# ScalarE's squares of the next samples behind the pair evictions instead of in front of them

### Which function is being tuned?

```python
def reference(x, coords, ln_g, ln_b, wq, bq, wk, bk, wv, bv, wqp, bqp, wkp, bkp, wvp, bvp, wo, bo, pscale, W):
    frames = pad(x).reshape(256, 32, 512)
    h = einsum('bfh,kh->bfk', frames, dct_basis)
    # attention: 8 heads of 64, and 4 points of 3 coordinates per head
    y = layernorm(layernorm(h), ln_g, ln_b)
    q_s, k_s, v_s = y @ wq + bq, y @ wk + bk, y @ wv + bv      # split in heads
    q_p, k_p = y @ wqp + bqp, y @ wkp + bkp
    logits = q_s @ k_s.T / 8 - squared_distance(q_p, k_p) * pscale
    h = h + (softmax(logits) @ v_s) @ wo + bo
    # expert layer: the expert of a row is picked by its normalised channel 0
    z = layernorm(h)
    e = sum(z[..., 0:1] > BINS, axis=-1)                       # 0..7
    return h + z @ W[e]
```

### Which lines change?

In each of the first four steps of the pair loop on ScalarE, the eviction of the pair's result now comes first and the square of a tile of the next block after it. Nothing else is different: the same instructions run, with the same waits.

```diff
                         n = 2 * m + side
                         if first and n < CC:
                             folded_high(3 * CC + n)
+                        pair_features(i, m, side)
                         if nxt and n < T:
                             square(i + 1, n)
-                        pair_features(i, m, side)
                 if first:
```

### Where does the old version spend its time?

One profiled execution on the slowest core, in us unless ns is written; L12 is line 12 of the kernel. 1 busy time (PEld: TensorE's weight loads), 2 busy tenths in 40 slices (PEclk: granted clock), 3 DMA queues, 4 the chain that ended last, 5 costly groups with the idle time before them and its releaser, 6 DMA issues. The chain is left out here.

```text
span 1407.8 us, 31840 instructions
## 1 busy us (share of the span) xinstructions
PE 1303.7 (93%) x12062; PEld 1060.9 (75%) x12063; DVE 747.5 (53%) x1695; ACT 476.7 (34%) x821; POOL 445.7 (32%) x638
## 2 busy tenths in 40 slices
PE   3899999999999999999999999999998819999997
PEld 3687777778878787878788787878786707878776
DVE  5436463636464554537364645545370656656654
ACT  3342424242424334342524343342423421111111
POOL 3111313222332223132223322231321144565654
PEclk9799999999999999999999999999999959999999
DMA  9230615040413314040403133140103433444443
GB/s 208 53 52 10 62 28 69 19 65 30 52 45 37 57 25 80 9 74 22 60 30 52 46 35 58 24 78 11 45 23 90 144 106 111 151 153 161 154 148 96
DMA packets 52144, 97.50 MB, mean 69 GB/s; under 512 B 13886, under 2 KB 14270, under 8 KB 52106
## 3 DMA queue, kind: packets, MB, share of 16 engines
q1 hardware_dynamic: 34290, 60.18, 22.2%
q0 software_dynamic: 13712, 35.86, 8.2%
q10 hardware_dynamic: 4104, 0.93, 0.6%
HBM read 49.96 MB, written 35.82 MB: 61 GB/s over the span
## 5 line engine op out<-in xcount | busy, mean ns | idle before, releaser
L1176 PE MATMUL qk_out<-frames_t_high,wqk_high 128*128 128x512 f32 (+1 forms) x640 | 256.3, 401 | 12.1 <-ACT q_features L703 10.7
L1176 PE MATMUL qk_out<-frames_t_high,wqk_low 128*128 128x512 f32 (+1 forms) x640 | 252.9, 395 | 0.0
L1176 PE MATMUL qk_out<-frames_t_low,wqk_high 128*128 128x512 f32 (+1 forms) x640 | 252.3, 394 | 0.0
L1176 PE MATMUL row_out<-w_ffn_halves,z_t_high 128*128 x568 | 184.0, 405 | 5.4 <-DVE z_t_low L1124 1.9
L1176 PEld LDWEIGHTS qk_out<-frames_t_high,wqk_high 128*128 128x128 f32 (+1 forms) x640 | 117.3, 183 | 48.2 <-ACT q_features L703 16.7
L516 POOL TENSOR_TENSOR prob<-prob,prob_scale 128x256 f32<-128x256 f32 x64 | 39.6, 618 | 335.1 <-DVE prob_scale L936 335.1
L1176 PEld LDWEIGHTS qk_out<-frames_t_high,wqk_low 128*128 128x128 f32 (+1 forms) x640 | 117.3, 183 | 32.1
L1176 PEld LDWEIGHTS qk_out<-frames_t_low,wqk_high 128*128 128x128 f32 (+1 forms) x640 | 117.6, 184 | 30.4
L924 DVE TENSOR_REDUCE score_max<-scores 128x8 f32<-128x256 f32 x64 | 26.7, 417 | 205.2 <-PE scores L1293 191.1
L1176 PEld LDWEIGHTS row_out<-w_ffn_halves,z_t_high 128*128 128x128 f32 x568 | 103.0, 189 | 29.7 <-issue 10.8
L771 ACT ACTIVATE z_t_high<-transposed 128x512 fp32r<-128x512 f32 x71 | 42.5, 599 | 211.7 <-PE transposed L1427 211.7
(11 more groups left out here) (210 smaller groups left out, 2588.4 us busy)
## 6 DMA issues: line engine op xcount, KB each, us to landing
h_rows<-h SPq DMA_DIRECT2D x64, 257.5 KB, 2.6
samples<-in_x SPq DMA_DIRECT2D x64, 128.0 KB
w_ffn_halves<-in_L_ffn_W SPq DMA_DIRECT2D x8, 1024.0 KB, 7.5
samples<-in_x SPq DMA_DIRECT2D x64, 120.0 KB
q_features<-v SPq DMA_DIRECT2D x66, 96.0 KB
k_features<-v SPq DMA_DIRECT2D x66, 96.0 KB
gathered<-h_rows,index_now POOLq DMA_INDIRECT x71, 3.4
out<-result,index_now POOLq DMA_INDIRECT x71, 2.9
```

Source lines behind the costliest of these rows:

```text
L1176: last = pe.matmul(out_ap, w, m, start=start and n == 1, stop=stop and n == 3 * len(pairs), skip_group_check=not (start and stop))
```

### How fast was the old version?

| | |
|---|---|
| time, median of 3 runs | 1408.74 us (1407.9 to 1410.09) |
| profiled execution, its time | 1409.6 us |
| its span | 1407.8 us |
| TensorE matmuls busy | 1303.7 us (93%) |
| VectorE busy | 747.5 us (53%) |
| ScalarE busy | 476.7 us (34%) |
| GpSimd busy | 445.7 us (32%) |
| mean granted TensorE clock | 0.971 |
| DMA moved | 97.50 MB |

### What was predicted before the run?

The prediction took TensorE to bound the 16 blocks: 14 blocks times 1.05 us is 14.7 us off 1408.7, giving 1394.0, and with 0.5 us allowed for returning waits 1394.5 us, range 1392.0 to 1399.0.

### What happened to the run time?

Faster: a run takes 1.2% less time than it did.

The changed kernel took 1392.94 us (median of 4 runs, 1389.98 to 1395.35), beside 1409.41 us (4 runs, 1407.9 to 1413.4) for the kernel before. The measured ratio is 0.9878 with a 95% interval of 0.9847 to 0.9908: faster by 1.2%.

What follows compares the result with a forecast made beforehand.

Steps and rivals of the forecast that it cites:

- The stall and its size: First q pair of a block: TensorE waits for ScalarE's eviction queued behind a square; 1.05 us lost per block.
- The count: 14 blocks have the q eviction wait; block 0 has none, and the last block has no squares.
- No new wait: Later pair products: an eviction and a square take about 2.1 us of 2.78, so TensorE gets no new wait.
- What became later: Fourth square, scales and folding of next samples: 1.6 us later, hidden in GpSimd's 14.74 us of idle time.
- the counter-case of the prediction: VectorE or GpSimd chain ends last: 15 blocks each lose 1.6 us, gain 1.05; about 1417 us; slower by over 0.2%: 0.02.
- The forecast total: Whole kernel: 1394.5 us, from 1408.7 less 14.7 us, with 0.5 us allowed; faster by over 0.2% with chance 0.94.
- the allowance: 0.5 us added to the forecast time for small waits that come back elsewhere.
- The rival: Theory B of the experiments: each of four squares before an eviction costs 0.63 us on TensorE's path; no chance given.

### Why was the prediction right?

The main cause of the measured gain: in 14 blocks TensorE no longer waits for the first q eviction, which stood on ScalarE's in-order queue behind a square whose input VectorE had not centred yet. A steady block took 64.42 us before and 63.38 us after, and between the first and the last scores matmul 979.8 against 965.0 us, 14.8 us. With the square of the first tile alone moved behind the eviction the kernel took 1391.5 us (ratio 0.9861), and with the other three alone moved 1408.8 us (0.9997).

- **The stall and its size.** The prediction read 1.05 us lost per block from the starts of the matmuls: 1.17 us from one to the next instead of 0.23, and 0.11 us more in front of the one after. The block period fell by 1.04 us. The view of waits alone would have given 10.7 us (14 times 0.79), which is too little: the end of a matmul in the profile lies 0.39 us behind its start, while the next can start after 0.23, so the idle time listed leaves out a part of what is lost. Starts compared with starts give the loss.
- **The count.** 14 waits was right, though the one in block 1 was only 0.47 us. The first block has no such wait before the change: its first q eviction ended at 85.57 us, and TensorE, which makes six matmuls of folded weights between the products there, began the next q product at 87.03. The last block has no squares.
- **No new wait.** The prediction said that an eviction and a square together take about 2.1 us of the 2.78 us of a product, so that the later evictions stay on time. After the change ScalarE is idle for 0.58 us before the k eviction and starts it 0.42 us after the start of the product's last matmul, and TensorE has no wait on ScalarE at the pair products.
- **What became later.** The prediction let the fourth square, and with it the next samples' scales on GpSimd, come 1.6 us later, hidden in 14.74 us of GpSimd's idle time. They did shift, and GpSimd's idle time after the folding went from 14.74 to 11.96 us. The shift was 1.74 us; the rest of the 2.78 us is that the scores, and with them the work that GpSimd waits for, now come 1.04 us sooner. So the counter-case of the prediction, in which the later folding becomes the last to end in every block and the kernel takes about 1417 us, did not occur.
- **The forecast total.** It was 1394.5 us (range 1392.0 to 1399.0): 14 blocks times 1.05 us, less 0.5 us for waits that might come back. 1392.94 was measured. The sum of 14.7 us met 14.8 in the profiled stretch of the blocks, and that it met it to 0.1 is in part chance: the twelve even intervals gained 12.70 us, the two before them only 1.58, and the ends of the stretch some 0.5 that the sum did not have. No wait came back that would have used the allowance. The measured difference of the medians, 16.5 us, is larger than the 14.2 forecast, and that of the profiled spans is 19.6. For the profiled pair the rest is mostly not the change's: 3.7 us had arisen before the first instruction whose order changed (79.40 against 83.08 us), in a set-up that ran with a granted clock of 0.83 and 0.75 instead of 0.76 and 0.67. Two kernels with the first square still in front of the eviction, one with the other three moved behind and one with two squares in front, are as slow as before or slower, and yet reached the same instruction at 79.58 and 78.68 us: an early start does not go with the change. The set-up, in which that instruction came between 78.68 and 83.08 us, can move a time by more than the 2.3 us by which the forecast gain was short, so that the time fell that near to the forecast is partly luck.

The rival, that ScalarE's work in front of an eviction is what costs, fails in two more kernels. With ScalarE's order of before, and VectorE centring each tile right behind its mean, the square stood in front and the kernel took 1394.9 us (ratio 0.9882) with the same 63.38 us per block: ScalarE waited 1.47 us for VectorE instead of 3.23, and the length of that wait, not the order, was what counted. And with the first two squares in front of the first q eviction, the amount of squaring unchanged, the kernel took 1417.7 us (1.0059), the stall having grown by the 0.67 us in each block that the second square adds.

The Trainium skill says in "Perfetto Trace Analysis", under "Tensor Engine Instruction (MATMUL, LD_WEIGHTS)", that a matmul's end in a profile is computed and not observed, and that ScalarE and VectorE are strictly first in, first out. The trace before fits the first without proving it: listed ends lie 0.16 us behind the next start all through a product (0.39 against 0.23). It agrees with the second for ScalarE: the eviction's input was ready at about 482.6 us but it began at 484.74, right behind the square.

### What carries over to other kernels?

On an engine that works in order, ask of each pair of neighbours which one has its input first and which one frees a buffer that the bounding engine needs; work with time to spare, such as statistics for the next block, goes behind the one that frees. What matters is whether the release still comes before the buffer is asked for. A 0.63 us square whose input comes early fits into the slack; the same square waiting 3.2 us for another engine does not, and once the slack is gone a second square costs its whole 0.67 us. Measure such a loss from start to start of the waiting engine's instructions, and count it in steady blocks, where here it could be read to some hundredths of a us while whole runs of one kernel scattered by several microseconds.

### What did the runs show that was not expected?

The set-up before the first block takes several microseconds more or less from run to run, and the granted clock differs with it: with 0.76 and 0.67 granted in the stretches 20 to 40 and 40 to 60 us, the first eviction into wv_high started at 83.08 us, with 0.79 and 0.67 (centring tile by tile) at 81.98, with 0.83 and 0.75 (after) at 79.40, and with 0.83 and 0.74 (two squares in front) at 78.68. The Trainium skill says in "TensorE: Matmul & The Clock Gate", under "What's actually happening", that the throttled state is the default, that activity releases it, and that the number of slow matmuls at the start varies between runs of one kernel. The profiles here, each of another kernel but with the same set-up, fit the last of these. Within one kernel the time goes with the clock as well: of the ten runs with squares two to four behind, the four with a mean granted clock of 0.970 or 0.971 took 1411.1 to 1413.1 us, and the six with 0.974 to 0.976 took 1406.6 to 1408.8.

The intervals from block 1 to 2 and from 2 to 3 are longer and less even than the later ones, while every later interval of one kernel stays within about 0.1 us of the others. The traces show two reasons. In each of the two TensorE sits idle once for 1.9 to 2.4 us in the midst of the scores matmuls, a wait for which the profile names no releaser. After the change the first of these waits is 2.44 us, and its interval is 2.39 us longer than the even ones. And in some kernels the granted clock fell behind that wait: the mean of the interval from block 1 to 2 is 1.00 before and after, but 0.98 with the centring tile by tile (68.49 us) and 0.97 with two squares in front (68.20 us), and of the one from block 2 to 3 it is 0.98 with two squares in front (68.80 us) and 0.97 with squares two to four behind (68.04 us). The matmuls right behind the wait then stand 0.21 us apart instead of 0.12. With the centring tile by tile this cost 1.2 us. What decides whether the clock falls there stays open: it fell behind waits of 2.00 to 2.36 us, and not behind one of 2.44 us in the kernel after. The wait for a transfer of 1.50 us was seen with the centring tile by tile alone, and its cause is open too.
